# Three block ends without a GpSimd drain, a down projection as one fp32 product, and stores issued one tile later, in a three-stage attention and mixture-of-experts kernel

## The chip, the cores and the metric

The kernel runs on one core of a Trainium2 chip. The metric is the device time of one execution in microseconds (us), lower is better. Engines are named as in the profile: PE (TensorE matmuls), PEld (its weight loads), DVE (VectorE), ACT (ScalarE), POOL (GpSimd), SP (SyncE); a name with a q (POOLq, SPq) is the engine's instruction queue: its branches, drains, semaphore and DMA-issuing instructions.

## The reference

2,048 tokens (32 x 64) of width 256, all in float32. First cross attention with 32 query heads of width 8 over 8 key/value heads (keys and values are the same tensor `ctx`), then a mixture of 64 experts with inner width 64, the best 8 per token, and a shared expert:

```python
x = x + attention(layernorm(x), ctx, ctx)
h = layernorm(x)
shared = (silu(h @ shared_gate.T) * (h @ shared_up.T)) @ shared_down.T
shared = sigmoid(h @ shared_expert_gate.T) * shared
top_vals, top_idx = top_k(softmax(h @ router.T), 8)
top_vals = top_vals / sum(top_vals)
for each expert e of 64:                     # gate_up (128, 256), down (256, 64)
    g, u = split(h @ gate_up[e].T)
    out += ((silu(g) * u) @ down[e].T) * (weight of e in the token's top 8, else 0)
x = x + out + shared
```

## The kernel before

The program has three stages, each an `nc.Block` in which the five engines run their own instruction lists; semaphores (`Steps` counts them by round and name) order them. A block ends with a barrier over the five engines, ahead of which POOL executes a drain.

**route** (L115 on) works through T = 16 tiles of 128 tokens in T + LAG = 20 rounds; `now(s, n)` gives the tile that is n steps behind in round s. Tile by tile it computes attention scores on PE (L430) with their maxima on DVE (L551), transposes (L448), exponentials on ACT (L336), the value product (L501), the layer norms (L544 is the shift of the first one; L598 that of the second), the router's logits, the shared expert, the top 8, and each token's place in the list of each of its experts (`pos`, L636). POOL then copies every token's row 8 times into the lists in DRAM by indirect DMAs (L748, 8 per tile, from a ring of UR = 4 rows). Ahead of them POOL writes constants (L712 to L739); DVE turns one of them, `base`, into two bf16 halves (L557, a cast, and L559).

The weights are loaded in the same stage. `w_gu` (128 partitions) comes in 16 pieces. The down weights are 64 x 256 per expert: `w_dn` has 128 partitions, the upper 64 of which hold a second copy's low part. SP loads both copies of a piece of four experts (128 x 1024, 512 KB) into one of two buffers `dn_in` (L273, two pieces at the start and then one per round), ACT casts it to fp32r in `w_dn` (L357) and DVE subtracts that from the loaded piece in the rows 64 to 127 (L651). The load of piece c waits for the subtraction of piece c - 2.

**experts** (L755 on) works on 192 tiles of 128 rows, each of one expert, in a pipeline LAG = 4 tiles deep. SP reads the expert's rows (L828, a ring of U = 8), PE transposes them (L859), multiplies with `w_gu` (L867), ACT makes the silu (L894), DVE the product `hid`, written twice side by side (L927), PE transposes it (L853) so that both copies of the 64 inner columns lie on 128 partitions, DVE makes its fp32r value `hid_hi` (L912) and the rest `hid_lo` (L921), and PE multiplies both with `w_dn` (L876 and L877). ACT copies the result out of PSUM (L900), and POOL scatters it by an indirect DMA (L810). Registers with each tile's expert and rows are loaded by SP and PE for up to 24 tiles (FETCH) at a time.

**combine** (L941 on) has 16 tiles of 128 tokens. SP loads the 8 expert results of each token in two halves of 512 KB (L972, a ring `got` of U = 4 tiles). ACT makes 5 diagonal matrices with the weights (L981), PE sums 5 of the 8 results with them (L1001, fp32, each in two records), DVE adds the other three and x (L1025, L1028, L1031, L1034), and ACT issues the store (L986, the last one L988). ACT's order is written out: in step s the five diagonals of tile s, then the wait for DVE's sum of tile s - 1 and its store. `diag` has two buffers, so those of tile s wait for PE's sum of tile s - 2.

Of the kernel before, what the change touches and what calls it, by code (L numbers as in the profile page):

```python
# [5 lines left out]
F32 = mybir.dt.float32  # L6
# [8 lines left out]
P = 128  # L15
# [74 lines left out]
def moe_block(nc, x, keys_in, vals_in, gate_up, down, shared_in, shared_down, out):  # L90
    lists = nc.dram_tensor("lists", [E * CAP, ROW], F32).ap()
    results = nc.dram_tensor("results", [N * TOPK, C], F32).ap()
    x_tiles = x.rearrange("(n b) s c -> (b s) n c", b=2)
    out_tiles = out.rearrange("(n b) s c -> (b s) n c", b=2)
    with ExitStack() as ctx:
        def sb(name, shape, dt=F32):
            return ctx.enter_context(nc.sbuf_tensor(name, shape, dt))

        keep = dict(
            w_gu=sb("w_gu", [P, E, CH, P]),  # L100
            w_dn=sb("w_dn", [P, E, C], F32R),
            acc=sb("acc", [P, T, C]),
            ident=sb("ident", [P, P]),
            weights=sb("weights", [P, T, TOPK]),
            esum=sb("esum", [P, T]),
            tile_row=sb("tile_row", [1, TILES], I32),
            tile_exp=sb("tile_exp", [1, TILES], I32),
            tile_exp_f=sb("tile_exp_f", [P, TILES]),
        )
        route(nc, keep, lists, x_tiles, keys_in, vals_in, gate_up, down, shared_in, shared_down)  # L110
        experts(nc, keep, lists, results)
        combine(nc, keep, results, out_tiles)


def route(nc, k, lists, x_tiles, keys_in, vals_in, gate_up, down, shared_in, shared_down):  # L115
# [3 lines left out]
    with ExitStack() as ctx:  # L119
        def sb(name, shape, dt=F32):  # L120
            return ctx.enter_context(nc.sbuf_tensor(f"route_{name}", shape, dt))
# [26 lines left out]
        dn_in = [sb(f"dn_in{u}", [P, EC, C]) for u in range(2)]  # L148
# [67 lines left out]
        dn_loaded = [sem(f"dn_loaded{u}") for u in range(2)]  # L216
# [35 lines left out]
        act_dn = Steps(sem("act_dn"), "high")  # L252
        dve_dn = Steps(sem("dve_dn"), "low")
# [3 lines left out]
        block = ctx.enter_context(nc.Block())  # L257
# [3 lines left out]
        split = [0] + [1] * T + [0] * (LAG - 1)  # L261
        chunks = [list(range(sum(split[:s]), sum(split[:s + 1]))) for s in range(T + LAG)]
# [6 lines left out]
        def _(sp):  # L269
            def down_rows(c):  # L270
                if c >= 2:
                    sp.wait_ge(*dve_dn.past(c - 2, "low"))
                sp.dma_start(dn_in[c % 2][:, :, :], down[:, c * EC:(c + 1) * EC]).then_inc(dn_loaded[c % 2], 16)  # L273
# [3 lines left out]
            for s in range(T):  # L277
                for c in chunks[s + 1]:
                    if s >= 1:
                        down_rows(c)  # L280
                u = s % 2
                if s >= 2:
                    sp.wait_ge(*pe_t.past(s - 2, "t3"))
                for j in range(4):
                    sp.dma_start(keys[u][32 * j:32 * j + 32, :, j, :], keys_in[s, 32 * j:32 * j + 32]
                                 ).then_inc(key_in[u], 16)
                if s >= 2:
                    sp.wait_ge(*pe_v.past(s - 2, "weighed"))
                sp.dma_start(vals[u][:, :, :, :], vals_in[s]).then_inc(val_in[u], 16)
                if s == 0:  # L290
                    sp.dma_start(w_fs[:, :, :], shared_in).then_inc(small_in, 16)
                    sp.dma_start(w_sd[:, :], shared_down).then_inc(small_in, 16)
# [12 lines left out]

        @block.scalar
        def _(act):
# [33 lines left out]
            for s in range(T + LAG):  # L341
# [189 lines left out]
        def _(dve):  # L531
# [29 lines left out]
            for s in range(T + LAG):  # L561
# [142 lines left out]
        def _(pool):  # L704
# [36 lines left out]

            for e in range(T):
# [12 lines left out]
def experts(nc, k, lists, results):  # L755
# [3 lines left out]
    with ExitStack() as ctx:  # L759
# [16 lines left out]
        hid_hi = [sb(f"hid_hi{u}", [P, P], F32R) for u in range(2)]  # L776
        hid_lo = [sb(f"hid_lo{u}", [P, P], F32R) for u in range(2)]
# [11 lines left out]
        passed = sem("passed")  # L789
        loaded = [sem(f"loaded{u}") for u in range(U)]  # L790
# [7 lines left out]
        dve_t = Steps(sem("dve_t"), "high", "low")  # L798
# [3 lines left out]
        block = ctx.enter_context(nc.Block())  # L802
# [35 lines left out]
        def _(pe):  # L838
# [6 lines left out]
            def step(s, u):  # L845
# [3 lines left out]
                if live(s, 3, TILES):  # L849
                    pe.wait_ge(*dve_h.past(s - 3, "hid"))  # L850
                    if later(s, 5):
                        pe.wait_ge(*dve_t.past(s - 5, "low"))
# [18 lines left out]
                if live(s, 4, TILES):  # L871
                    pe.wait_ge(*dve_t.past(s - 4, "low"))
# [3 lines left out]
                    pe.matmul(ps_o[b][:, :], hid_hi[b][:, :], w, start=True, stop=False)  # L876
                    pe.matmul(ps_o[b][:, :], hid_lo[b][:, :], w, start=False, stop=True).then_inc(*pe_o.up("o"))  # L877
# [27 lines left out]
        def _(dve):  # L905
            def step(s, u):
                b = u % 2
                if live(s, 3, TILES):
# [3 lines left out]
                    dve.tensor_copy(hid_hi[1 - b][:, :], ps_h[1 - b][:, :]).then_inc(*dve_t.up("high"))  # L912
# [6 lines left out]
                if live(s, 3, TILES):  # L919
                    dve.wait_ge(*dve_t.past(s - 3, "high"))  # L920
                    dve.tensor_tensor(hid_lo[1 - b][:, :], ps_h[1 - b][:, :], hid_hi[1 - b][:, :].bitcast(F32),  # L921
                                      ALU.subtract).then_inc(*dve_t.up("low"))
# [19 lines left out]
def combine(nc, k, results, out_tiles):  # L942
    acc, weights, ident = k["acc"], k["weights"], k["ident"]
    with ExitStack() as ctx:
# [15 lines left out]
        block = ctx.enter_context(nc.Block())  # L960
# [14 lines left out]
        def _(act):  # L975
            act.wait_ge(*divided.past(0, "weights"))
            for s in range(T):
# [6 lines left out]
                if s >= 1:  # L984
# [86 lines left out]
```

## Time and profile before

| what | us |
|---|---|
| median of 3 runs | 546.72 (546.58 to 549.18) |
| the profiled execution's own time | 548.84 |
| its span in the profile | 546.9 |
| PE busy | 438.9 (80%) |
| DVE busy | 353.9 (65%) |
| ACT busy | 321.3 (59%) |
| POOL busy | 321.1 (59%) |
| route, until the first load of experts is issued | 226.1 |
| experts, until the first load of combine is issued | 490.5 |

The span is from the first to the last instruction in the profile; the own time of the same execution is 1.9 us more, and lies 2.1 us above the median. In a timeline row the first number is the start in us from the span's start, the second the time in us from the start of the row's first instruction to the end of its last; then engine, line, operation, what is written and read, and in brackets how long the engine had been idle and what released it. In a windows row each engine has its busy time and the number of its instructions; PEclk is the share of full speed granted to TensorE (0.5 is 1.2 GHz, 1.00 is 2.4 GHz).

### The profile page before, as it was taken

The numbers are of one execution on the slowest core, as the hardware profiler recorded it, in microseconds if no ns is written. First come the engines' busy times: TensorE is split into PE (matmuls) and PEld (weight loads), VectorE is DVE, ScalarE is ACT, GpSimd is POOL, SyncE is SP. The second block draws the span as 40 slices with busy tenths as digits, with TensorE's granted clock in tenths as the row PEclk, the third lists the DMA queues.
The fourth block names the chain that finished last, engine by engine and source line by source line (L and its number), as shares of the span: only waits on it lengthen the run. The fifth ranks groups of instructions, "written<-read, shape, count | busy, mean of one in ns | idle before, by whom it ended". The sixth has DMA issues, their size and how long they took to land. (4 is left out here: it accounts for less than half of the span.)

```text
span 546.9 us, 15349 instructions
## 1 busy us (share of the span) xinstructions
PE 438.9 (80%) x2918; PEld 328.0 (60%) x2919; DVE 353.9 (65%) x1706; ACT 321.3 (59%) x986; POOL 321.1 (59%) x346
## 2 busy tenths in 40 slices
PE   2789999999998642398999989998998998707876
PEld 1345444444444321297888888887888888605654
DVE  4647877777777443086777777777777776613664
ACT  2446675676766431176777767776776777504453
POOL 4001777777777767057777777777777777710000
PEclk9969999999999765599999999999999999957999
DMA  8755776888887323466666666666666554009995
GB/s 290 275 173 196 240 249 212 296 272 308 277 286 266 112 98 107 114 176 200 191 192 204 184 200 190 184 200 183 188 192 194 171 145 108 0 13 362 401 396 212
DMA packets 72641, 112.93 MB, mean 206 GB/s; under 512 B 13002, under 2 KB 56218, under 8 KB 72608
## 3 DMA queue, kind: packets, MB, share of 16 engines
q1 hardware_dynamic: 53360, 74.21, 44.4%
q0 software_dynamic: 15360, 34.66, 17.4%
q10 hardware_dynamic: 3888, 3.67, 2.0%
q8 instruction: 15, 0.25, 0.2%
q14 instruction: 18, 0.15, 0.1%
HBM read 66.85 MB, written 54.00 MB: 221 GB/s over the span
## 5 line engine op out<-in xcount | busy, mean ns | idle before, releaser
L810 POOL DMA_INDIRECT results<-experts_made,experts_goes x192 | 187.0, 974 | 75.2 <-DVE experts_junk L915 31.3
L748 POOL DMA_INDIRECT lists<-route_row,route_pos x128 | 128.0, 1000 | 84.2 <-DVE acc L637 47.8
L867 PE MATMUL experts_ps_gu<-w_gu,experts_rows_t 128*128 x768 | 125.8, 287 | 0.0
L867 PEld LDWEIGHTS experts_ps_gu<-w_gu,experts_rows_t 128*128 128x128 f32 x768 | 101.5, 192 | 5.2 <-issue 1.1
L889 ACT COPY experts_rows_t<-experts_ps_t 128x256 f32<-128x256 f32 x192 | 71.7, 374 | 43.9 <-PE experts_ps_t L859 43.9
L859 PE MATMUL experts_ps_t<-ident,experts_rows 128*128 128x128 f32 x384 | 75.0, 278 | 15.6 <-DMA experts_rows<-lists 15.6
L900 ACT COPY experts_made<-experts_ps_o 128x256 f32<-128x256 f32 x192 | 71.4, 372 | 25.5 <-PE experts_ps_o L877 16.3
L876 PE MATMUL experts_ps_o<-w_dn,experts_hid_hi 128*128 x192 | 73.0, 380 | 6.1 <-DVE experts_hid_lo L921 4.6
L430 PE MATMUL route_ps_s<-route_keys,route_q_t 128*128 128x512 f32 x128 | 66.1, 641 | 3.1 <-DVE route_mx L551 2.2
L853 PE MATMUL experts_ps_h<-ident,experts_hid 128*128 128x128 f32 x192 | 53.3, 278 | 13.2 <-DVE experts_hid_lo L921 4.2
L1001 PE MATMUL combine_ps<-got,diag 128*128 128x256 f32 x160 | 40.6, 406 | 27.0 <-DMA got<-results 19.2
L912 DVE CAST experts_hid_hi<-experts_ps_h 128x128 fp32r<-128x128 f32 x192 | 55.6, 290 | 9.7 <-issue 5.8
L927 DVE TENSOR_TENSOR experts_hid<-experts_silu,experts_ps_gu 128x128 f32<-128x128 f32 x192 | 53.7, 280 | 10.7 <-ACT experts_silu L894 6.9
L936 DVE TENSOR_SCALAR experts_goes<-experts_goes_f 128x1 int32<-128x1 f32 x192 | 29.0, 151 | 45.8 <-DMA results<-experts_made,experts_goes 44.3
L859 PEld LDWEIGHTS experts_ps_t<-ident,experts_rows 128*128 128x128 f32 x384 | 47.3, 142 | 18.2 <-DMA experts_rows<-lists 16.4
L894 ACT ACTIVATE experts_silu<-experts_ps_gu 128x64 f32<-128x64 f32 x192 | 42.9, 223 | 23.8 <-PE experts_ps_gu L867 8.6
L921 DVE TENSOR_TENSOR experts_hid_lo<-experts_ps_h,experts_hid_hi 128x128 fp32r<-128x128 f32 x192 | 54.8, 286 | 0.1
L877 PE MATMUL experts_ps_o<-w_dn,experts_hid_lo 128*128 x192 | 54.2, 282 | 0.0
L1001 PEld LDWEIGHTS combine_ps<-got,diag 128*128 128x128 f32 x160 | 30.6, 200 | 36.8 <-issue 19.2
L915 DVE SCALAR_TENSOR_TENSOR experts_junk<-experts_rows,tile_exp_f 128x8 f32<-128x8 f32 x192 | 42.3, 221 | 14.4 <-DMA experts_rows<-lists 14.2
L981 ACT ACTIVATE diag<-ident,weights 128x128 f32<-128x128 f32 x80 | 25.0, 389 | 39.7 <-DVE acc L1025 23.8
L336 ACT ACTIVATE route_probs<-route_ps_t 128x512 f32<-128x512 f32 x64 | 37.2, 589 | 17.8 <-PE route_ps_t L448 17.8
(136 smaller groups left out, 639.7 us busy)
## 6 DMA issues: line engine op xcount, KB each, us to landing
experts_rows<-lists SPq DMA_DIRECT2D x192, 136.0 KB
got<-results SPq DMA_DIRECT2D x32, 512.0 KB, 7.4
lists<-route_filler SPq DMA_DIRECT2D x8, 1088.0 KB, 6.1
route_dn_in<-in_down SPq DMA_DIRECT2D x16, 512.0 KB
w_gu<-in_gate_up SPq DMA_DIRECT2D x16, 512.0 KB
results<-experts_made,experts_goes POOLq DMA_INDIRECT x192
route_keys<-in_keys SPq DMA_DIRECT2D x64, 32.0 KB
route_vals<-in_vals SPq DMA_DIRECT2D x16, 128.0 KB, 2.2
```

The costliest lines, as they stand in the source:

```text
L430: pe.matmul(ps_s[i % 2][:, :], q_t[b % 2][:, n, 2 * h:2 * h + 2, :], keys[b % 2][:, n, :, :].rearrange("p j t -> p (j t)"), start=True, st ...
L748: pool.indirect_dma_start(out=lists, out_offset=bass.IndirectOffsetOnAxis(ap=pos[u][:, j:j + 1], axis=0), in_=row[u][:, :], in_offset=None ...
L810: pool.indirect_dma_start(out=results, out_offset=bass.IndirectOffsetOnAxis(ap=goes[u][:, 0:1], axis=0), in_=made[u][:, :], in_offset=None ...
L859: mm = pe.transpose(ps_t[b][:, c, :], rows[u % U][:, c * P:(c + 1) * P], ident[:, :])
L867: mm = pe.matmul(ps_gu[1 - b][:, :], rows_t[1 - b][:, c, :], w_gu_flat[:, bass.ds(e + c * P if c else e, P)], start=c == 0, stop=c == CH - 1)
L876: pe.matmul(ps_o[b][:, :], hid_hi[b][:, :], w, start=True, stop=False)
L877: pe.matmul(ps_o[b][:, :], hid_lo[b][:, :], w, start=False, stop=True).then_inc(*pe_o.up("o"))
L889: nc.scalar.copy(rows_t[b][:, :, :], ps_t[b][:, :, :]).then_inc(*act_t.up("t"))
L900: nc.scalar.copy(made[v][:, :], ps_o[b][:, :]).then_inc(*act_o.up("o"))
L912: dve.tensor_copy(hid_hi[1 - b][:, :], ps_h[1 - b][:, :]).then_inc(*dve_t.up("high"))
L921: dve.tensor_tensor(hid_lo[1 - b][:, :], ps_h[1 - b][:, :], hid_hi[1 - b][:, :].bitcast(F32), ALU.subtract).then_inc(*dve_t.up("low"))
L1001: mm = pe.matmul(ps[b][:, :], diag[b][:, j - FIRST, :], got[u][:, j, :], start=j == FIRST, stop=j == TOPK - 1)
```

## The change

All three blocks are built with `no_gpsimd_drain=True`: POOL executes no drain at their ends; the barrier stays. The down weights are loaded once, into rows 0 to 63 of `w_dn` (64 x 1024, 256 KB a piece, four pieces in each of the first four rounds), with neither cast nor subtraction; POOL sets rows 64 to 127 to zero after its last constant; SP waits for the pieces at the end of the stage. The experts stage makes one fp32 product with `hid_t`, whose upper rows are zero, in place of `hid_hi` and `hid_lo`. In the last stage the store of tile s - 2 follows the diagonals of tile s. The diff, cut to its core:

```diff
-            w_dn=sb("w_dn", [P, E, C], F32R),
+            w_dn=sb("w_dn", [P, E, C]),
...
-        block = ctx.enter_context(nc.Block())
+        block = ctx.enter_context(nc.Block(no_gpsimd_drain=True))
...
             def down_rows(c):
-                if c >= 2:
-                    sp.wait_ge(*dve_dn.past(c - 2, "low"))
-                sp.dma_start(dn_in[c % 2][:, :, :], down[:, c * EC:(c + 1) * EC]).then_inc(dn_loaded[c % 2], 16)
+                sp.dma_start(w_dn[0:I, c * EC:(c + 1) * EC, :], down[:, c * EC:(c + 1) * EC]).then_inc(dn_loaded, 16)
...
                     sp.dma_start(w_sd[:, :], shared_down).then_inc(small_in, 16)
-                    for c in chunks[1]:
+                    sp.wait_ge(const_fill, 1)
+                if s < 4:
+                    for c in range(4 * s, 4 * s + 4):
                         down_rows(c)
-                    sp.wait_ge(const_fill, 1)
...
             sp.wait_ge(gu_loaded, T * 16)
+            sp.wait_ge(dn_loaded, T * 16)
...
-                for n in chunks[s]:
-                    act.wait_ge(dn_loaded[n % 2], n // 2 * 16 + 16)
-                    nc.scalar.copy(w_dn[:, n * EC:(n + 1) * EC, :], dn_in[n % 2][:, :, :]).then_inc(*act_dn.up("high"))
...
-                for n in chunks[s]:
-                    dve.wait_ge(*act_dn.past(n, "high"))
-                    rest = w_dn[I:P, n * EC:(n + 1) * EC, :]
-                    dve.tensor_tensor(rest, dn_in[n % 2][I:P, :, :], rest.bitcast(F32), ALU.subtract
-                                      ).then_inc(*dve_dn.up("low"))
...
+            for n in range(4):
+                pool.memset(w_dn[I:P, n * E // 4:(n + 1) * E // 4, :], 0.0).then_inc(dn_clear, 1)
+            pool.wait_ge(dn_clear, 4)
...
-                    pe.matmul(ps_o[b][:, :], hid_hi[b][:, :], w, start=True, stop=False)
-                    pe.matmul(ps_o[b][:, :], hid_lo[b][:, :], w, start=False, stop=True).then_inc(*pe_o.up("o"))
+                    pe.matmul(ps_o[b][:, :], hid_t[b][:, :], w, start=True, stop=True).then_inc(*pe_o.up("o"))
...
+            for u in range(2):
+                dve.memset(hid_t[u][I:P, :], 0.0).then_inc(cleared, 1)
+            dve.wait_ge(cleared, 2)
...
-                    dve.tensor_copy(hid_hi[1 - b][:, :], ps_h[1 - b][:, :]).then_inc(*dve_t.up("high"))
+                    dve.tensor_copy(hid_t[1 - b][0:I, :], ps_h[1 - b][0:I, :]).then_inc(*dve_t.up("copy"))
...
-                    dve.tensor_tensor(hid_lo[1 - b][:, :], ps_h[1 - b][:, :], hid_hi[1 - b][:, :].bitcast(F32),
-                                      ALU.subtract).then_inc(*dve_t.up("low"))
...
+            def store(n):
+                act.wait_ge(*summed.past(n, "both"))
+                act.dma_start(out_tiles[:, n, :], acc[:, n, :]).then_inc(stored, 16)
...
-                if s >= 1:
-                    act.wait_ge(*summed.past(s - 1, "both"))
-                    act.dma_start(out_tiles[:, s - 1, :], acc[:, s - 1, :]).then_inc(stored, 16)
-            act.wait_ge(*summed.past(T - 1, "both"))
-            act.dma_start(out_tiles[:, T - 1, :], acc[:, T - 1, :]).then_inc(stored, 16)
+                if s >= 2:
+                    store(s - 2)
+            for s in range(T - 2, T):
+                store(s)
...
-        down=np.concatenate([w["down_proj"].transpose(2, 0, 1)] * 2),
+        down=w["down_proj"].transpose(2, 0, 1),
```

Three places show how instructions move. On POOL, between the last constant and the first scatters, before (`upto` is the last constant):

```order
L738 MEMSET route_upto 64x64
L739 AFFINE_SELECT route_upto<-route_upto 64x64 [waits route_chain]
L748 DMA lists<-route_row,route_pos 139264x272 [waits route_act_d,route_dve_c,route_dve_p]
L748 DMA lists<-route_row,route_pos 139264x272 x7
L748 DMA lists<-route_row,route_pos 139264x272 [waits route_act_d,route_dve_c,route_dve_p]
```

and with the change (its line numbers are its own):

```order
L723 MEMSET route_upto 64x64
L724 AFFINE_SELECT route_upto<-route_upto 64x64 [waits route_chain]
L728 MEMSET w_dn 64x4096 x4
L737 DMA lists<-route_row,route_pos 139264x272 [waits route_dve_c,route_act_d,route_dve_p,route_dn_clear]
L737 DMA lists<-route_row,route_pos 139264x272 x7
```

Four memsets of 64 x 4096 stand between them. On DVE at the start of the rounds, before (from the first norm's shift to the first maxima of the second tile):

```order
L544 SCALAR_TENSOR_TENSOR route_shift<-route_mean,route_rstd 128x4 [waits route_act_ln,route_dve_ln]
L557 CAST route_base<-route_base_f 128x64 [waits route_const_rank]
L559 TENSOR_TENSOR route_base<-route_base_f,route_base 64x64 [waits route_dve_base]
L536 BN_STATS route_stats<-acc 128x6 [waits route_x_in1,route_const_q]
...
L544 SCALAR_TENSOR_TENSOR route_shift<-route_mean,route_rstd 128x4 [waits route_act_ln,route_dve_ln]
L651 TENSOR_TENSOR w_dn<-route_dn_in,w_dn 64x1024 [waits route_act_dn]
L551 TENSOR_REDUCE route_mx<-route_ps_s 128x8 [waits route_pe_m,route_pe_s]
L551 TENSOR_REDUCE route_mx<-route_ps_s 128x8 [waits route_pe_s] x3
```

and with the change:

```order
L534 SCALAR_TENSOR_TENSOR route_shift<-route_mean,route_rstd 128x4 [waits route_act_ln,route_dve_ln]
L547 CAST route_base<-route_base_f 128x64 [waits route_const_rank]
L549 TENSOR_TENSOR route_base<-route_base_f,route_base 64x64 [waits route_dve_base]
L526 BN_STATS route_stats<-acc 128x6 [waits route_x_in1,route_const_q]
...
L534 SCALAR_TENSOR_TENSOR route_shift<-route_mean,route_rstd 128x4 [waits route_act_ln,route_dve_ln]
L541 TENSOR_REDUCE route_mx<-route_ps_s 128x8 [waits route_pe_m,route_pe_s]
L541 TENSOR_REDUCE route_mx<-route_ps_s 128x8 [waits route_pe_s] x3
```

The cast and what follows it keep their order; the subtraction between the shift and the maxima is gone. On ACT at the end of combine, before:

```order
L981 ACTIVATE diag<-ident,weights 128x128 x4
L986 DMA out<-acc 128x256 [waits combine_summed]
L981 ACTIVATE diag<-ident,weights 128x128 [waits combine_pe_sum]
L981 ACTIVATE diag<-ident,weights 128x128 x4
L986 DMA out<-acc 128x256 [waits combine_summed]
L988 DMA out<-acc 128x256 [waits combine_summed]
```

and with the change:

```order
L973 ACTIVATE diag<-ident,weights 128x128 x4
L966 DMA out<-acc 128x256 [waits combine_summed]
L973 ACTIVATE diag<-ident,weights 128x128 [waits combine_pe_sum]
L973 ACTIVATE diag<-ident,weights 128x128 x4
L966 DMA out<-acc 128x256 [waits combine_summed] x3
```

Ahead of the last diagonals stands the store of tile 13 with the change, where that of tile 14 stood; three stores follow them instead of two.

## Rows read from the trace of the kernel before

**Rows 1.** The page's first part: busy time, share of the span, instructions

```profile
PE 438.9 (80%) x2918; PEld 328.0 (60%) x2919; DVE 353.9 (65%) x1706; ACT 321.3 (59%) x986; POOL 321.1 (59%) x346
```

**Rows 2.** Window at the second block's end: us, five engines, PEclk, DMA share, GB/s

```profile
484.00:490.00 6.00, 0.00 (x0) 0.00 (x0) 0.00 (x0) 0.00 (x0) 0.00 (x0) 0.50 0.00 0
```

**Rows 3.** The blocks' lines: instructions, min/median/max ns, first and last start

```profile
L119 POOLq DRAIN  x1: 2678/2678/2678, 221.3 to 221.3; - x1
...
L759 POOLq DRAIN  x1: 7087/7087/7087, 483.2 to 483.2; - x1
```

**Rows 4.** Lines L810 and L748, POOL's scatters, columns as in rows 3

```profile
L810 POOL DMA_INDIRECT results<-experts_made,experts_goes x192: 972/973/987, 235.9 to 480.8; - x192
...
L748 POOL DMA_INDIRECT lists<-route_row,route_pos x128: 955/961/1464, 51.5 to 218.6; - x128
```

**Rows 5.** Timeline of one expert tile on PE

```profile
332.66 0.38 PE L876 MATMUL experts_ps_o<-w_dn,experts_hid_hi 128*128 x1
...
333.00 0.27 PE L853 MATMUL experts_ps_h<-ident,experts_hid 128*128 128x128 f32 x1
...
333.74 0.38 PE L876 MATMUL experts_ps_o<-w_dn,experts_hid_hi 128*128 x1
```

**Rows 6.** Timeline of a late round of route

```profile
157.14 1.22 DVE L651 TENSOR_TENSOR w_dn<-route_dn_in,w_dn 64x1024 fp32r<-64x1024 f32 x1
...
157.72 1.46 POOL L748 DMA_INDIRECT lists<-route_row,route_pos  x1 [0.30 <-issue]
...
159.31 0.22 DVE L657 TENSOR_REDUCE route_nlmax<-route_lg 128x1 f32<-128x64 f32 x1 [0.95 <-ACT route_lg L409]
...
160.29 1.03 ACT L357 CAST w_dn<-route_dn_in 128x1024 fp32r<-128x1024 f32 x1
...
162.24 0.60 ACT L336 ACTIVATE route_probs<-route_ps_t 128x512 f32<-128x512 f32 x1 [0.91 <-PE route_ps_t L448]
```

**Rows 7.** Timeline, the wait ahead of POOL's last 16 scatters

```profile
199.47 0.95 POOL L748 DMA_INDIRECT lists<-route_row,route_pos  x1 [1.61 <-DVE route_pos L636]
```

**Rows 8.** Lines L714 and L715, memsets on POOL, columns as in rows 3

```profile
L714 POOL MEMSET route_keys<- x2: 953/955/957, 0.8 to 1.7; 128x1024 f32 x2
...
L715 POOL MEMSET route_mx<- x1: 527/527/527, 2.6 to 2.6; 128x512 f32 x1
```

**Rows 9.** Timeline of the first rounds

```profile
7.13 0.23 POOL L739 TENSOR_SCALAR_AFFINE_SELECT route_upto<-route_upto 64x64 bf16<-64x64 bf16 x1
...
8.16 0.18 DVE L557 CAST route_base<-route_base_f 128x64 bf16<-128x64 f32 x1
...
14.65 0.50 PEld L430 LDWEIGHTS route_ps_s<-route_keys,route_q_t 128*128 128x128 f32 x2 [1.66 <-DVE route_mx L551]
...
21.99 1.22 DVE L651 TENSOR_TENSOR w_dn<-route_dn_in,w_dn 64x1024 fp32r<-64x1024 f32 x1
...
23.99 2.48 PE L430 MATMUL route_ps_s<-route_keys,route_q_t 128*128 128x512 f32 x4 [2.17 <-DVE route_mx L551]
```

**Rows 10.** Timeline of DVE's L610 in two rounds

```profile
153.24 0.38 DVE L610 TENSOR_SCALAR route_picked<-route_marked 128x64 bf16<-128x64 f32 x1
...
163.72 0.19 DVE L610 TENSOR_SCALAR route_picked<-route_marked 128x64 bf16<-128x64 f32 x1
```

**Rows 11.** Window in the first rounds, columns as in rows 2

```profile
25.00:36.00 11.00, 9.53 (x39) 4.33 (x37) 5.43 (x9) 2.67 (x5) 0.00 (x0) 0.53 0.48 158
```

**Rows 12.** Windows of combine, columns as in rows 2

```profile
499.00:540.00 41.00, 33.31 (x140) 25.50 (x140) 23.74 (x56) 21.07 (x68) 0.00 (x0) 0.99 1.01 392
...
539.00:540.00 1.00, 1.00 (x6) 0.89 (x5) 0.31 (x1) 0.67 (x3) 0.00 (x0) 1.00 0.55 202
```

**Rows 13.** Timeline of combine's end

```profile
538.26 2.42 PE L1001 MATMUL combine_ps<-got,diag 128*128 128x256 f32 x10 [0.72 <-ACT diag L981]
...
539.34 1.57 ACT L981 ACTIVATE diag<-ident,weights 128x128 f32<-128x128 f32 x5 [1.13 <-DVE acc L1025]
...
540.96 2.43 PE L1001 MATMUL combine_ps<-got,diag 128*128 128x256 f32 x10 [0.28 <-ACT diag L981]
```

More of the change, by code:

```diff
@@ L147, in route @@
         vals = [sb(f"vals{u}", [P, 2, 4, 32]) for u in range(2)]
-        dn_in = [sb(f"dn_in{u}", [P, EC, C]) for u in range(2)]
         q_tok = sb("q_tok", [P, G, P])
@@ L215, in route @@
         val_in = [sem(f"val_in{u}") for u in range(2)]
-        dn_loaded = [sem(f"dn_loaded{u}") for u in range(2)]
+        dn_loaded = sem("dn_loaded")
+        dn_clear = sem("dn_clear")
         gu_loaded = sem("gu_loaded")
@@ L251, in route @@
         dve_p = Steps(sem("dve_p"), "placed", "top", "pos", "shared")
-        act_dn = Steps(sem("act_dn"), "high")
-        dve_dn = Steps(sem("dve_dn"), "low")
         pe_tab = Steps(sem("pe_tab"), "count", "ends", "row", "expert")
@@ L256, in route @@
                         "where", "where2", "where_r", "exp_f", "exp", "trow", "row")
-        block = ctx.enter_context(nc.Block())
+        block = ctx.enter_context(nc.Block(no_gpsimd_drain=True))
         LAG = 4
         later_norms = [(1, 2), (3,)]
-        split = [0] + [1] * T + [0] * (LAG - 1)
-        chunks = [list(range(sum(split[:s]), sum(split[:s + 1]))) for s in range(T + LAG)]
         parts = lists.rearrange("(n e r) c -> n r e c", n=8, r=CAP)
@@ L277, in _ @@
             for s in range(T):
-                for c in chunks[s + 1]:
-                    if s >= 1:
-                        down_rows(c)
                 u = s % 2
@@ L775, in experts @@
         hid = [sb(f"hid{u}", [P, 2, I]) for u in range(2)]
-        hid_hi = [sb(f"hid_hi{u}", [P, P], F32R) for u in range(2)]
-        hid_lo = [sb(f"hid_lo{u}", [P, P], F32R) for u in range(2)]
+        hid_t = [sb(f"hid_t{u}", [P, P]) for u in range(2)]
         made = [sb(f"made{u}", [P, C]) for u in range(U)]
@@ L789, in experts @@
         passed = sem("passed")
+        cleared = sem("cleared")
         loaded = [sem(f"loaded{u}") for u in range(U)]
@@ L797, in experts @@
         pe_h = Steps(sem("pe_h"), "h")
-        dve_t = Steps(sem("dve_t"), "high", "low")
+        dve_t = Steps(sem("dve_t"), "copy")
         pe_o = Steps(sem("pe_o"), "o")
@@ L801, in experts @@
         dve_to = Steps(sem("dve_to"), "sum", "goes")
-        block = ctx.enter_context(nc.Block())
+        block = ctx.enter_context(nc.Block(no_gpsimd_drain=True))
         @block.gpsimd
@@ L851, in step @@
                     if later(s, 5):
-                        pe.wait_ge(*dve_t.past(s - 5, "low"))
+                        pe.wait_ge(*dve_t.past(s - 5, "copy"))
                     pe.transpose(ps_h[1 - b][:, :], hid[1 - b][:, :, :], ident[:, :]).then_inc(*pe_h.up("h"))
@@ L871, in step @@
                 if live(s, 4, TILES):
-                    pe.wait_ge(*dve_t.past(s - 4, "low"))
+                    pe.wait_ge(*dve_t.past(s - 4, "copy"))
                     if later(s, 6):
@@ L918, in step @@
                         accum_out=goes_f[:, u:u + 1]).then_inc(*dve_to.up("sum"))
-                if live(s, 3, TILES):
-                    dve.wait_ge(*dve_t.past(s - 3, "high"))
-                    dve.tensor_tensor(hid_lo[1 - b][:, :], ps_h[1 - b][:, :], hid_hi[1 - b][:, :].bitcast(F32),
-                                      ALU.subtract).then_inc(*dve_t.up("low"))
                 if live(s, 1, TILES):
@@ L959, in combine @@
         stored = sem("stored")
-        block = ctx.enter_context(nc.Block())
+        block = ctx.enter_context(nc.Block(no_gpsimd_drain=True))
         by_tile = results.rearrange("(n p k) c -> n p k c", p=P, k=TOPK)
@@ L983, in _ @@
                 ins.then_inc(*act_diag.up("diag"))
-                if s >= 1:
-                    act.wait_ge(*summed.past(s - 1, "both"))
-                    act.dma_start(out_tiles[:, s - 1, :], acc[:, s - 1, :]).then_inc(stored, 16)
-            act.wait_ge(*summed.past(T - 1, "both"))
-            act.dma_start(out_tiles[:, T - 1, :], acc[:, T - 1, :]).then_inc(stored, 16)
+                if s >= 2:
+                    store(s - 2)
+            for s in range(T - 2, T):
+                store(s)
             act.wait_ge(stored, T * 16)
```

## The prediction

> **What bounds the kernel now.** The first view is the page's busy times [rows 1]: PE has the largest share, 80%, and no engine is near the whole span. Such shares average three stages with different limits, so I read each stage for what ends its waits.
>
> The windows at the block ends come first. For 6 us after 484 no engine has an instruction and the DMA engines move nothing [rows 2]. What runs there is in the rows of the blocks' lines [rows 3]: POOL's queue executes a drain of 7.09 us from 483.2 on, and at the end of route one of 2.68 us from 221.3. The barrier opens right behind each, so here a drain is worth its whole length.
>
> In experts, POOL makes 192 scatters from 235.9 to 480.8, one every (480.8 - 235.9) / 191 = 1.282 us, 0.97 busy and 0.3 between two [rows 4]. PE starts one tile 1.08 us after the last (332.66 to 333.74) [rows 5]: it has 0.2 us to spare, and POOL's queue sets the stage's time.
>
> In route, POOL starts its last two tiles' scatters after a wait of 1.61 us for a `pos` of DVE [rows 7] and ends 16 scatters of 0.96 us with 0.30 between them later [rows 4, 6], at 199.5 + 16 x 1.26 = 219.7. So the chain of tiles through PE, ACT and DVE sets the end of the rounds, not POOL. In a late round the two operations that the change removes lie beside that chain: behind L651 DVE is idle for 0.95 us, behind L357 ACT is idle for 0.91 us, each waiting for a result of the chain [rows 6].
>
> In combine the DMA engines are full from 499 to 540, then down to 0.55 in the last us: the loads of `got` set the time until about 539.6 [rows 12]. After that the last tiles count.
>
> **The change part by part.** The sum is made against the profiled execution, 548.84.
>
> Drains: -2.68 - 7.09 = **-9.8**. POOL waits for its scatters by semaphore before the drain in either block, so that what the next stage reads is in place without it.
>
> Loads of the down weights: half the bytes, off `dn_in`, cost 0. They are issued in the first four rounds and read only behind the end of route. SP issues 3 more of them ahead of the second tile's keys, but the bytes ahead of those keys stay about the same, since a piece has half the size. The rows don't show the effect of a late key; I leave 0 to +1 us for it.
>
> L357 and L651: 16 x 1.03 us of ACT and 16 x 1.22 us of DVE go. In the steady rounds this is worth 0, because both are covered by the idle times above; POOL's scatters get shorter (1.46 us beside L651 against a median of 0.96 [rows 4, 6]), but POOL then waits longer for `pos`. One of the 16 is on the chain: at 21.99 L651 stands between the shift and the first maxima, and PE waits 2.17 us for those maxima [rows 9]. Its 1.22 us go: **-1.2**.
>
> Memsets: POOL's memsets of 1024 and 512 columns take 0.955 and 0.527 us [rows 8], so 0.836 ns a column and 0.955 + 3072 x 0.000836 = 3.5 us for 4096; four take 14.1 us, from 7.36 (the end of L739) to 21.4. POOL's first scatter is at 51.5 [rows 4]: 30 us of cover, cost 0 on POOL. But DVE's cast L557 starts at 8.16 [rows 9], inside the first memset, and on this trace DVE's short single-input operations grow beside POOL's work: L610 takes 0.38 us in one round and 0.19 in another [rows 10]. DVE executes in order, and its maxima are waited for by PE already (1.66 us at 14.65 [rows 9]), so a late cast moves the whole chain. The bounds are 0 (no hold) and the end of the first memset: 7.36 + 3.5 - 8.16 = 2.7 us. I take the upper, **+2.7**, because L610 shows that such an operation is held and for the rest of what POOL is doing, and a memset is one long operation. The Trainium skill, page "SBUF — State Buffer", section "Who interferes with whom", speaks against the change here: a cast can take the ports that DVE shares with GpSimd, and the one that comes second is blocked until the other's instruction is over. By that rule the sum has this +2.7, without it 0.
>
> PE's clock: from 25 to 36 TensorE is granted 0.53, that is mostly 1.2 GHz, and is busy 9.5 of 11 us [rows 11]; before it stood still for 2.17 us [rows 9]. At 2.4 GHz this work would take some 4.4 us less, of which about 3.5 would show, as DVE's maxima lie between. The change alters the wait ahead of it (shorter by 1.2). I count 0, with -3.5 as one end.
>
> Experts: one fp32 product of 256 columns takes two records. Ten records in a row take 2.43 us in combine [rows 13], so (2.43 - 0.38) / 9 = 0.228 each and 0.456 for a product (0.38 is the usual time of one). Both fp32r products now take 0.34 (332.66 to 333.00 [rows 5]). PE's tile grows by 0.12 to 1.20 us, still under POOL's 1.28; DVE's L921 goes. Cost **0**. If that cover were gone, every 0.1 us of a tile would be 19 us.
>
> Combine: PE waits for ACT 0.72 and 0.28 us ahead of its last two tiles, and ACT waits 1.13 us for DVE's sum before the last diagonals [rows 13]. With the store one tile later that sum is not waited for. The last loads end at 539.6, so the last tile can start at most 1.4 us earlier; I take the sum of the two waits, **-1.0**. Behind it nothing changes: sums, one store.
>
> The sum: 548.84 - 9.8 - 1.2 + 2.7 - 1.0 = 539.5. The profiled execution lies 2.1 above the median, for which I see no cause in one stage; against the median it is **537.5**.
>
> **The rivals.**
> (A) The cast isn't held by the memset: no +2.7, so 534.8. For it: L610's growth could be something else. Against it: nothing else differs between its two rows but POOL's state.
> (B) With L651 gone, PE's wait before 25 is short enough for the clock to stay at 2.4 GHz: -3.5, so 534.0, or 531.3 along with A. For it: PE is idle for 2.17 us, and half of that goes. Against it: other idle times remain.
> (C) The other side: the cast never gets in between two memsets and is held until the fourth ends, at 21.4. That is 13.2 us instead of 2.7: 537.5 + 10.5 = 548.0, and with a second stretch at half the clock behind such a pause of PE (3.5) 551.5, slower than before. It decides from a hold of 12 us on. For it: POOL has the four queued back to back. Against it: POOL's queue leaves 0.3 us between scatters, and beside those L610 was late by no more than 0.2 us.
> (D) The drains don't bring their length, because the reads of lists or results wait for the same thing a moment later: 546.0. Against it: DMA is at 0 all the while [rows 2].
> (E) The fp32 product makes PE the bound of experts: with 1.33 us a tile, 0.05 x 192 = +9.6, so 547.1. For it: only 0.08 us of margin is left by my estimate, and waits for ACT and DVE lie inside a tile. Against it: combine's rows price the product on the same engine.
>
> **How the numbers follow.** Forecast as summed 0.45, A 0.18, B 0.15, C 0.07, D 0.07, E 0.04, anything else 0.04. The likeliest gives 537.5. The range goes from 532.0 (B with part of A) to 541.5 (the sum with a late key, 1 us, no gain in combine, 1, and 2 us of spread such as the runs before show); it leaves out C, D and E, 0.18 together. A measurement of this kernel can tell some 0.5%, 2.7 us, from no change. Faster than 544.0 are the forecast, A, B and most of the rest: 0.85. Within are D, E and the milder half of C: 0.11. Slower than 549.4 is C with the clock: 0.04.
>
> **What would show it.** In the profile of the changed kernel: no drain of POOL's queue above 0.1 us, and the first load of experts and of combine within a few us of POOL's last scatter; the memsets at 3.5 us each, the cast long or late until about 10.9; PE at 0.5 or 1.00 between 25 and 36; the rounds of route as long as before; scatters of experts still every 1.28 us, with a PE tile of 1.20; PE's last tile without a wait for ACT. The prediction is wrong if the cast ends after 12, if the scatters of experts come slower than every 1.29 us, or if the gaps at the block ends stay above 5 us.

## The result and the profile after

The changed kernel took 543.59 us (median of 20 runs, 538.58 to 547.66) against 546.94 of the kernel before (median of 20, 545.03 to 549.37): ratio 0.9932, 95% interval 0.9914 to 0.9950. It is 3.7 us faster by that ratio, where 9.4 were forecast, and lies outside the range given. The ratio leaves out three runs of the changed kernel that lie over 1.5% above its fastest (546.86 to 547.66).

The profiled execution, its own time 545.87, has a span of 542.7 where that of before has 546.9. The first part of its page:

```profile
PE 456.7 (84%) x2918; PEld 333.5 (61%) x2919; DVE 305.3 (56%) x1500; ACT 306.6 (57%) x970; POOL 330.2 (61%) x350
```

DVE and ACT have lost the work that was taken from them, 49 and 15 us of busy time [rows 1]; hardly any of that shows in the span. Read by stage (POOL's scatters and SP's first loads, in us from the span's start; the kernel before in brackets):

| boundary | after | before | difference of the piece |
|---|---|---|---|
| first scatter of route | 58.3 | 51.5 | +6.8 |
| last scatter of route | 224.9 | 218.6 | -0.5 |
| first load of experts | 229.7 | 226.1 | -2.7 |
| first scatter of experts | 239.8 | 235.9 | +0.3 |
| last scatter of experts | 485.5 | 480.8 | +0.8 |
| first load of combine | 488.0 | 490.5 | -7.1 |
| end | 542.7 | 546.9 | -1.7 |

The block ends give what the drains took [rows 3], 2.7 and 7.1 us, and combine gives 1.7. But 6.8 us are lost before the first scatter. The second block's line has no drain of POOL's queue any more; what is left of it there, beside semaphores of 17 ns, is:

```profile
L748 POOLq COMPARE_BRANCH  x1: 38/38/38, 487.6 to 487.6; - x1
```

The timeline of the first 60 us has two things that the one of before has not:

```profile
7.42 13.91 POOL L728 MEMSET w_dn<- 64x4096 f32 x4
...
8.33 2.65 DVE L547 CAST route_base<-route_base_f 128x64 bf16<-128x64 f32 x1
...
47.18 3.75 PE L420 MATMUL route_ps_s<-route_keys,route_q_t 128*128 128x512 f32 x4 [4.38 <-issue]
```

The cast takes 2.65 us instead of 0.18 [rows 9]: it ends at 10.98, where the first memset does. And PE stands still for 4.38 us ahead of scores at 47.18, then runs four matmuls in 3.75 us that take 1.9 to 2.0 in later rounds. The releaser reads "issue", that is, none that the profile knows. The instruction reads a tile's keys, here the fourth tile's. The last row below is SP's issue of them, the others are the weights that it issued just ahead:

```profile
32.27 2.41 SPq L267 DMA_DIRECT2D w_dn<-in_down  x4
34.73 1.76 SPq L289 DMA_DIRECT2D w_gu<-in_gate_up  x3
36.53 3.55 SPq L276 DMA_DIRECT2D route_keys<-in_keys  x4
```

Before these, from 31 to 32, the DMA share is 0.00: nothing of the earlier rounds is left in the queue. So what stands ahead of these keys is the loads of one round: the values of a tile, four pieces of the down weights and three of the gate and up weights. The windows say how fast the DMA engines were (from the left: PE, PEld, DVE, ACT, POOL, then PEclk, DMA share and GB/s):

```profile
8.00:12.00 4.00, 2.13 (x6) 1.25 (x7) 3.71 (x6) 1.32 (x3) 4.00 (x2) 1.00 1.13 260
12.00:16.00 4.00, 2.74 (x4) 0.65 (x2) 2.78 (x15) 0.92 (x5) 4.00 (x2) 1.00 1.03 209
...
44.00:48.00 4.00, 0.82 (x1) 0.50 (x2) 0.00 (x0) 0.00 (x0) 0.00 (x0) 0.78 1.07 221
48.00:52.00 4.00, 4.00 (x16) 1.67 (x18) 2.53 (x10) 0.00 (x0) 0.00 (x0) 0.50 1.01 287
```

The queue is full and moves 209 to 287 GB/s; from 36 to 40, with the keys on their way, it is 219. The first two windows in the kernel before:

```profile
8.00:12.00 4.00, 2.30 (x6) 1.42 (x7) 2.91 (x14) 1.59 (x4) 0.00 (x0) 1.00 1.10 332
12.00:16.00 4.00, 3.91 (x7) 1.34 (x6) 2.58 (x10) 1.93 (x4) 0.00 (x0) 1.00 1.02 408
```

It is as full, and moves 332 and 408. What differs in the loads is that the pieces of the down weights now go to 64 partitions and not to 128. The clock falls to 1.2 GHz after PE's pause (0.78, then 0.50).

In experts the scatters keep their pace, (485.5 - 239.8) / 191 = 1.286 us. PE's tile with the one product, on the timeline:

```profile
334.28 0.60 PE L865 MATMUL experts_ps_o<-w_dn,experts_hid_t 128*128 x2
334.72 0.27 PE L842 MATMUL experts_ps_h<-ident,experts_hid 128*128 128x128 f32 x1
...
335.49 0.60 PE L865 MATMUL experts_ps_o<-w_dn,experts_hid_t 128*128 x2
```

From product to product it is 1.21 us, and 0.44 from the product to the next transpose (0.34 before [rows 5]). In combine PE's last tile waits for its load and no longer for ACT:

```profile
536.98 1.99 PE L992 MATMUL combine_ps<-got,diag 128*128 128x256 f32 x8 [0.44 <-DMA got<-results]
```

### The profile page after: what moved, and what is told of

Its sections match the earlier page's. It is cut to its first block and busy times, and to the rows that moved or that the text cites. A ratio compares the mean times of both kernels' runs of the same rounds, so it can differ in the third digit from the quotient of the medians.

```text
span 542.7 us, 14915 instructions
## 1 busy us (share of the span) xinstructions
PE 456.7 (84%) x2918; PEld 333.5 (61%) x2919; DVE 305.3 (56%) x1500; ACT 306.6 (57%) x970; POOL 330.2 (61%) x350
## 3 DMA queue, kind: packets, MB, share of 16 engines
q0 software_dynamic: 15360, 34.66, 17.8%
## 5 line engine op out<-in xcount | busy, mean ns | idle before, releaser
L737 POOL DMA_INDIRECT lists<-route_row,route_pos x128 | 123.1, 962 | 81.5 <-DVE acc L627 38.1
L856 PE MATMUL experts_ps_gu<-w_gu,experts_rows_t 128*128 x768 | 120.8, 280 | 0.0
L865 PE MATMUL experts_ps_o<-w_dn,experts_hid_t 128*128 x384 | 115.4, 382 | 0.5 <-DVE experts_hid_t L904 0.2
L420 PE MATMUL route_ps_s<-route_keys,route_q_t 128*128 128x512 f32 x128 | 67.5, 653 | 8.5 <-issue 4.4
L865 PEld LDWEIGHTS experts_ps_o<-w_dn,experts_hid_t 128*128 128x128 f32 x384 | 58.2, 192 | 1.6 <-issue 1.6
L904 DVE COPY experts_hid_t<-experts_ps_h 64x128 f32<-64x128 f32 x192 | 54.2, 282 | 8.7 <-issue 5.9
L992 PE MATMUL combine_ps<-got,diag 128*128 128x256 f32 x160 | 41.0, 405 | 17.8 <-DMA got<-results 17.7
L541 DVE TENSOR_REDUCE route_mx<-route_ps_s 128x8 f32<-128x512 f32 x64 | 43.6, 683 | 9.7 <-PE route_ps_s L420 9.0
L420 PEld LDWEIGHTS route_ps_s<-route_keys,route_q_t 128*128 128x128 f32 x128 | 23.3, 202 | 33.1 <-issue 19.7
L907 DVE SCALAR_TENSOR_TENSOR experts_junk<-experts_rows,tile_exp_f 128x8 f32<-128x8 f32 x192 | 40.7, 212 | 3.9 <-DMA experts_rows<-lists 3.9
```

The source lines that it names most:

```text
L420: pe.matmul(ps_s[i % 2][:, :], q_t[b % 2][:, n, 2 * h:2 * h + 2, :], keys[b % 2][:, n, :, :].rearrange("p j t -> p (j t)"), start=True, st ...
L737: pool.indirect_dma_start(out=lists, out_offset=bass.IndirectOffsetOnAxis(ap=pos[u][:, j:j + 1], axis=0), in_=row[u][:, :], in_offset=None ...
L856: mm = pe.matmul(ps_gu[1 - b][:, :], rows_t[1 - b][:, c, :], w_gu_flat[:, bass.ds(e + c * P if c else e, P)], start=c == 0, stop=c == CH - 1)
L865: pe.matmul(ps_o[b][:, :], hid_t[b][:, :], w, start=True, stop=True).then_inc(*pe_o.up("o"))
L904: dve.tensor_copy(hid_t[1 - b][0:I, :], ps_h[1 - b][0:I, :]).then_inc(*dve_t.up("copy"))
L992: mm = pe.matmul(ps[b][:, :], diag[b][:, j - FIRST, :], got[u][:, j, :], start=j == FIRST, stop=j == TOPK - 1)
```

## The experiments

Two theories of the lost 6.8 us. **L**: the keys stand in SP's queue behind the four pieces a round, each of which holds the queue for long, and PE's pause brings the slow clock. **C**: it is the held cast, which shifts the chain, with what the clock does behind it. Each kernel below ran against the kernel before on the same chip; its median stands beside the ratio's interval. "First scatter" is that of route in its profiled execution.

**1. One piece a round** (in the changed kernel)

```diff
-                if s < 4:
-                    for c in range(4 * s, 4 * s + 4):
-                        down_rows(c)
+                down_rows(s)
```

> The changed kernel with one piece of the down weights loaded in each of the 16 rounds, as the kernel before does, instead of four in each of the first four. Theory L (the fifth tile's keys stand in SP's queue behind the many pieces; PE waited for them 4.4 us, until 47.2, and then ran at 1.2 GHz): first scatter of route at about 53.5 instead of 58.3, no wait of PE above 1 us there, 543.6 - 5 = 538.5. Rival C (the delay is the one that the held cast puts on the chain, with the slow clock from 11 to 21): first scatter still about 58, time 543.

Measured: 537.03 us, ratio 0.9833 (0.9797 to 0.9869); first scatter at 50.4. No wait for keys is left. L holds: 6.6 us of median come back, 5.4 by the two ratios. This kernel lands where the prediction had put the changed one (537.5); how far that is luck is said under the memsets below. The late keys are the fourth tile's, which the expectations of runs 1 and 10 call the fifth.

**2. Memsets behind the cast**, the pieces as in the changed kernel

```diff
+            pool.wait_ge(*dve_base.past(0, "low"))
             for n in range(4):
```

> The changed kernel with its four memsets of the down weights' upper rows behind DVE's cast of base: POOL waits for the two halves of base. Theory L: the cast takes 0.18 us again, the first maxima come 2.7 us earlier, but the keys come when the queue has moved the pieces ahead of them, so that the first scatter moves by less than 1 us: 543. Rival C: first scatter 3 to 6 us earlier, 538 to 541.

Measured: 542.45 us, ratio 0.9899 (0.9860 to 0.9937); first scatter at 57.9. The cast takes 0.19 us again, and PE simply waits longer for the same keys. It now waits for the second tile's keys too:

```profile
21.39 3.50 PE L420 MATMUL route_ps_s<-route_keys,route_q_t 128*128 128x512 f32 x4 [2.85 <-issue]
...
46.84 3.75 PE L420 MATMUL route_ps_s<-route_keys,route_q_t 128*128 128x512 f32 x4 [5.07 <-issue]
```

The later pause grows from 4.38 to 5.07 us and ends 0.34 us earlier. C wanted the first scatter 3 to 6 us earlier, and it came 0.4 earlier, so C fails: as long as the keys are late the cast's delay is paid out of their wait.

**3. Both edits**

> The changed kernel with both edits: one piece a round, memsets behind the cast. Theory L with the sum of the prediction's other steps: 546.9 - 9.8 (drains) - 1.7 (last stage) - 1.2 (subtraction off the chain) + 1 (experts, 191 scatters a little slower) = 535; first scatter at 50 to 51. Rival C: no better than the better one of the two edits alone.

Measured: 534.23 us, ratio 0.9764 (0.9735 to 0.9793); first scatter at 47.5. With the keys in time, the cast's hold, with what the clock does behind it, is worth 537.03 - 534.23 = 2.8 us.

**4. Rows of zeros loaded**, four pieces a round on 128 partitions, no memset (the diff's lines are shortened)

```diff
-                sp.dma_start(w_dn[0:I, c * EC:(c + 1) * EC, :], ...
+                sp.dma_start(w_dn[:, c * EC:(c + 1) * EC, :], ...
...
-            for n in range(4):
-                pool.memset(w_dn[I:P, ...
...
-        down=w["down_proj"].transpose(2, 0, 1),
+        down=np.concatenate([w["down_proj"].transpose(2, 0, 1), np.zeros((I, E, C), np.float32)]),
```

> The changed kernel without memsets: each piece is loaded onto 128 partitions, its upper 64 rows zeros from memory (512 KB instead of 256 KB), still four a round. Theory W (a piece on 64 partitions takes the queue as long as one of twice the bytes on 128: the windows show 209 to 260 GB/s at a full DMA share where pieces on 64 partitions pass, and 332 to 408 before): keys as late as in the changed kernel, fourth tile's scores near 47, the cast at 0.18 us, 543. If time goes by bytes: 4 MB more at 380 GB/s in the first four rounds, 11 us, keys later by up to that: 550.

Measured: 541.37 us, ratio 0.9906 (0.9877 to 0.9935); first scatter at 54.9. One of its windows:

```profile
12.00:16.00 4.00, 3.91 (x7) 1.32 (x5) 2.80 (x10) 0.99 (x3) 0.00 (x0) 1.00 1.02 408
```

From 20 to 24, as full, it moves 361. Twice the bytes a piece, and the second tile's scores start at 21.8 instead of 21.4, the fourth's at 45.4 instead of 46.8 (run 2, whose cast is free too). So a piece of 256 KB on 64 partitions holds the queue about as long as one of 512 KB on 128. The Trainium skill, page "SBUF — State Buffer", section "Door 1: The DMA port swizzle", says that partitions 0 to 63 reach 8 of 16 ports and get half the bandwidth. By that rule the rates here, 209 to 226 GB/s against 361 to 408, are as they should be; the trace agrees.

**5. The kernel before, blocks without the drain**

```diff
-        block = ctx.enter_context(nc.Block())
+        block = ctx.enter_context(nc.Block(no_gpsimd_drain=True))
```

> The kernel before with the three block ends built without the GpSimd drain and nothing else. Theory of the prediction: -2.7 and -7.1 us, first load of experts 4.8 us and of combine 2.6 us behind the start of POOL's last scatter: 546.5 - 9.8 = 536.7. Rival D (what the drain waited for is waited for elsewhere): above 543.

Measured: 535.62 us, ratio 0.9802 (0.9755 to 0.9850), -10.8 us by the ratio. The first loads come 4.8 and 2.5 us behind the start of the last scatters (7.5 and 9.7 before). The gain of 9.8 is within the interval, and rival D is out. Its profile also has the first rounds at full clock, worth 3.8 us (last section).

**6. The kernel before, later store**

```diff
-                if s >= 1:
-                    act.wait_ge(*summed.past(s - 1, "both"))
-                    act.dma_start(out_tiles[:, s - 1, :], acc[:, s - 1, :]).then_inc(stored, 16)
+                if s >= 2:
+                    store(s - 2)
```

> The kernel before with the store of tile s - 2 behind the diagonals of tile s and nothing else. Theory of the prediction: -1.0 us (545.5), the last tile's first product starts without a wait for ACT. The changed kernel's last stage was 1.7 us shorter: if all of that is the store, 544.8. Rival: nothing, the loads set the time, 546.5.

Measured: 545.19 us, ratio 0.9961 (0.9935 to 0.9986); combine takes 54.6 us instead of 56.4. That is 1.8 us by the profile and 0.8 to 3.6 us by the interval; the sum had 1.0.

**7. Small memsets** (run 1 with 16 of 64 x 1024 in place of four of 64 x 4096)

> The changed kernel with one piece of the down weights a round (as in the run before that took 537.0) and the upper rows cleared in 16 memsets of 64 x 1024 instead of four of 64 x 4096, at the same place. Theory of the lock (a cast waits for the end of the memset that runs when it comes, and gets in before the next): the cast takes at most 1 us instead of 2.8, and the time falls by 1.8 to 2.8 us, to 534.2 to 535.2. Rival C in small (the cast can't get in between memsets queued back to back): the cast is held until 21, 545 or more.

Measured: 534.05 us, ratio 0.9750 (0.9711 to 0.9789). The sixteen memsets take 14.39 us from 7.42 on. The cast:

```profile
8.42 0.89 DVE L545 CAST route_base<-route_base_f 128x64 bf16<-128x64 f32 x1
```

It is held for what is left of a memset of 0.94 us and ends at 9.31, 12 us before the last of a row queued back to back. That is the mechanism of the prediction, and rival C of the prediction is out.

**8. Product over 64 rows**, one piece a round, no memset, no zero rows

```diff
-                    w = w_dn_flat[:, bass.ds(expert(u, 4), C)]
-                    pe.matmul(ps_o[b][:, :], hid_t[b][:, :], w, start=True, stop=True)
+                    w = w_dn_flat[0:I, bass.ds(expert(u, 4), C)]
+                    pe.matmul(ps_o[b][:, :], hid_t[b][0:I, :], w, start=True, stop=True)
```

> The changed kernel with one piece a round, no memset at all, and the down product over 64 rows instead of 128 (no zero rows in either operand). Theory: the product's two records take as long with 64 rows as with 128, POOL's scatters still set the time of the stage, and the cast isn't held: the same as with both edits, 534.2 plus or minus 1. If a product over 64 rows is slower or its weights load slower, experts gets longer than 245.7 us from its first scatter to its last: above 536.

Measured: 583.44 us, ratio 1.0660 (1.0619 to 1.0701). The theory missed by 49 us. Experts took 295.2 us from its first scatter to its last instead of 245.7. PE's timeline:

```profile
333.85 0.70 PE L859 MATMUL experts_ps_o<-w_dn,experts_hid_t 64*128 x2
334.48 0.33 PE L836 MATMUL experts_ps_h<-ident,experts_hid 128*128 128x128 f32 x1
...
335.40 0.48 PE L859 MATMUL experts_ps_o<-w_dn,experts_hid_t 64*128 x1
```

The tile is 1.55 us (333.85 to 335.40), and 192 x 1.55 = 298. From the product to the next transpose it is 0.63 us instead of 0.44, with PEld idle for 0.33 before the transpose's weights on nothing that the profile shows; the rest of the longer tile lies ahead of the product. The product's own two records take 0.70 us instead of 0.60. So what costs is mostly time around a product over 64 rows that stands among instructions over 128. The Trainium skill, page "TensorEngine Tiling (Array Packing)", section "Tiling Modes", says that changing the tiling mode drains TensorE. The gaps fit that; that they are this drain is not shown, since no run has the 64 rows without the change.

**9. One piece a round with rows of zeros loaded, no memset** (runs 1 and 4 together)

> The changed kernel with one piece a round, each on 128 partitions with 64 rows of zeros from memory (512 KB), and no memset on GpSimd. It loads 4 MB more than the run with both edits (534.2). If a piece on 64 partitions holds the queue as long as one on 128, nothing is lost by that; the cast isn't held and no memset is there: 533 to 534. If the bytes count, 534 to 537.

Measured: 534.24 us, ratio 0.9774 (0.9747 to 0.9802); first scatter at 45.9. 4 MB more cost nothing that the medians show. Its first scatter comes 1.5 us before run 3's, its last 0.4 us behind; why the lead is lost on the way was not looked into.

**10. Two pieces a round in eight rounds**

> The changed kernel (memsets where they are) with two pieces in each of the first eight rounds instead of four in four. One a round took 537.0, four 543.6. The keys' wait should fall with the pieces that stand ahead of them: at most 1 us of wait for the fifth tile's keys, 537 to 539. If the four in a row matter for another reason (their issue by SP), half way, 540.

Measured: 538.50 us, ratio 0.9858 (0.9828 to 0.9888); one wait of 0.55 us for keys, at 41.14. The wait follows the number of pieces ahead: none with one, 0.55 us with two, 4.38 with four, beside three pieces of the gate and up weights a round each time.

**11. Four pieces a round, in rounds 4 to 7**

> The changed kernel with the sixteen pieces four a round, but in rounds 4 to 7, which load one piece of the gate and up weights instead of three. If what matters is the room of the queue in a round (four pieces that take as long as 512 KB each at 380 GB/s, 5.5 us, one more, 1.4, keys and values 0.7: 7.6 us in a round of 10.5), the time is that of one piece a round, 537. If four pieces in a row always delay the next keys, 540 or more.

Measured: 539.26 us, ratio 0.9893 (0.9855 to 0.9930). PE waits twice for keys, the second time for 1.77 us at 86.08:

```profile
63.11 1.95 PE L420 MATMUL route_ps_s<-route_keys,route_q_t 128*128 128x512 f32 x4 [1.57 <-issue]
```

It lies between the two expectations. The sum over a round (7.6 of 10.5 us) leaves something out: by now POOL's scatters run too. Between 50 and 63 us their queue takes 30.2% of the 16 DMA engines' time; between 31 and 43 in the changed kernel, where no scatter has started, it takes none. 30% of 13 us is 3.9 us, about 3.2 in a round of 10.5, and with it the sum is about 10.8 us and the round is full. That is an estimate from those shares; how the scatters' packets mix with the loads was not tested. From the first scatter (48.7) to the last (218.9) it is 3.4 us longer than in run 1, as much as the two waits.

**12. The kernel before, without drains and with the later store**

> The kernel before with the block ends without a drain and the later store, that is the change without its new product and loads. The two alone took 535.6 and 545.2 beside 547.0, stage by stage -9.8 and -1.8. If they add: 535. If the new product and loads are worth something once their two faults are taken away (534.0 to 534.2 in three runs, of which 1.7 us by the shorter chain of the first rounds): about 1 to 2 us slower than those, 535 to 536.

Measured: 534.84 us, ratio 0.9813 (0.9775 to 0.9852), as expected if the two add. But the ratio is no better than run 5's (0.9802), so that the later store adds to the gain of the drains is seen in the stage alone (combine takes 54.3 us, in run 5 56.3). The new product and loads with their faults mended (runs 3, 7, 9: 0.9750 to 0.9774) are 0.4 to 0.6% better than this; the intervals still touch. Those three are the best versions: about 12 to 14 us faster than before, and 9 to 10 faster than the changed kernel.

## Why the prediction was wrong

**The drains** (-9.8): right, in size and place.

**The loads of the down weights** (0, with 0 to +1 for a late key): this step failed. It said that "the bytes ahead of those keys stay about the same, since a piece has half the size". For the second tile's keys that count is right: two pieces of 512 KB stood ahead of them (two and not one, so SP issues two more, not three), and now four of 256 KB. But it counted bytes, and the queue's time goes by the partitions that a piece reaches as well (run 4): where the cast is free, these keys are 2.85 us late (run 2). For the later tiles it counted nothing. There one piece of 512 KB a round became four of 256 KB, which is twice the bytes and, since each holds the queue about as long as 512 KB did, by estimate four times the time. The fourth tile's keys came 4.38 us late for it, behind one round's loads. The cost is 6.6 us of median (5.4 by ratio, run 1): the wait at 47.18, and much of the rest the four matmuls at 1.2 GHz behind it. This is nearly the whole error: with one piece a round the kernel takes 537.03. None of the three signs of being wrong that the prediction named came (the cast ended at 10.98, the scatters came every 1.286 us, the gaps at the block ends are 4.8 and 2.5 us): none of them watched the keys.

**L651 and L357** (-1.2 and 0): right in kind. PE's wait for the maxima fell from 2.17 us to 1.18 (changed kernel, runs 3 and 9). The first scatter of run 9 (45.9) comes 1.7 us before that of run 5 (47.7), both without a slow stretch of the clock. By the last scatter 0.7 is left of it (214.2 against 214.9; 1.0 to 1.2 in runs 3, 7 and 8).

**The memsets** (+2.7): the hold is right, the price in part luck. 3.51 us each (3.5 forecast); the cast ended at 10.98 (about 10.9 forecast). What it costs hangs on the clock. PE's second four scores in the changed kernel and in run 11, which both have the hold:

```profile
17.01 3.78 PE L420 MATMUL route_ps_s<-route_keys,route_q_t 128*128 128x512 f32 x4 [2.27 <-DVE route_mx L541]
```

```profile
17.01 1.98 PE L420 MATMUL route_ps_s<-route_keys,route_q_t 128*128 128x512 f32 x4 [2.36 <-DVE route_mx L541]
```

They end at 20.8 and 19.0, in run 1 at 19.6 (2.60 us behind a pause of 2.39); in run 3, where the cast is free, PE doesn't pause and they end at 17.8. In run 11 the granted clock stays at 1.00 until 61, no keys are late before that, and the first scatter is 1.2 us behind run 3's (48.7 against 47.5). In run 1 the clock reads 0.78 and 0.50 from 16 to 24, and it is 2.9 us behind. So by these profiles the hold alone costs about 1.2 us (run 10: 2.0, of which 0.55 are late keys), and the slow clock that came behind it in run 1 makes the rest. The forecast let the whole hold through to the end and counted nothing for the clock behind it; that the median agrees (2.8 us, runs 1 and 3), and with it that run 1 lands at the forecast, is in part luck. With nothing done against late keys, freeing the cast gives 1.1 us (run 2). The ground it gave was thin too: L610, its proof that such an operation is held, runs beside a scatter in both of its rows (scatters at 152.67 and 163.28), and only one of them is long.

**PE's clock** (0, with -3.5): in the changed kernel's profile the clock is 1.00 from 25 to 36, as rival B had it, and a slow stretch came later, behind the late keys. The step didn't see that the stretch at 1.2 GHz is not the same in every execution. See the last section.

**Experts** (0): right. PE's tile is 1.21 us (1.20 forecast), and the scatters keep their pace: from first to last 244.9 to 246.7 us with the new product over 128 rows, 244.9 to 245.8 with the old ones. But PE is now busy for 49.5 of the 50 us from 250 to 300 (46.2 before).

**Combine** (-1.0): the mechanism is right: PE's last tile waits for its load and not for ACT. The size isn't settled: 1.7 us in the changed kernel and 1.8 in run 6, but over the twelve profiles with the later store the stage takes 54.3 to 56.5 us (run 7 has the 56.5, with PE waiting for loads), against 56.3 and 56.4 in the two without.

**The sums of the rivals.** D is given as 546.0, but 537.5 + 9.8 is 547.3. And with 0.07, 0.04 and half of 0.07, D, E and the milder half of C make 0.145, not 0.11.

## What to carry to other kernels

Price a load by the time that it holds the queue, with the rate that loads onto as many partitions have in a trace, round by round, and ask for each small load behind it when it is due: here half the bytes on half the partitions took as long. A long GpSimd memset kept DVE's cast until it ended; put it behind the cast, or cut it up. When a term comes out right in the total, look whether its mechanism has the size too (the memsets, above). A gain and a loss can cover each other (run 2), so undo suspects together as well as one by one.

## What had not been expected

**A product over 64 rows among others over 128** costs a tile 0.34 us more (1.55 against 1.21) and the kernel 49 us (run 8). The zero rows look like waste, and with them PE's tile is short.

**The first rounds come in more than one version.** Runs 5 and 12 have route's instructions just as the kernel before, but their first scatters are at 47.7 and 49.1 and not at 51.5. A window of the kernel before, and the same of run 5:

```profile
28.00:32.00 4.00, 3.20 (x21) 1.57 (x22) 1.91 (x2) 0.89 (x2) 0.00 (x0) 0.50 0.00 0
```

```profile
28.00:32.00 4.00, 3.29 (x26) 1.49 (x24) 3.31 (x6) 2.02 (x3) 0.00 (x0) 1.00 0.41 81
```

Behind a pause of PE of 2.17 us in the one and 2.10 in the other, the clock fell to 1.2 GHz in one and stayed at 2.4 in the other, worth 3.8 us. In run 12, behind 2.01 us, it reads 0.57 from 24 to 28 and 1.00 after that. Such a choice in some executions would account for a good part of the spread of the kernel before (545.0 to 549.4) and of run 5 (534.6 to 541.2). The record has the mean granted clock of every execution, and there the two go together: among 17 of the kernel before, run beside run 5, the fastest (543.93 us) has 0.937 and the slowest (551.14) 0.919, and the slowest of run 5 (541.16) has 0.927 where its others have 0.939 to 0.946. Runs 3 and 9, with a pause of 1.18 us, spread over 2.2 and 1.3 us only and lie at 0.941 to 0.949. It doesn't hold for every kernel: in run 1, 536.19 us has 0.941 and 539.97 has 0.943. That the clock differs in the first rounds and not elsewhere is argued, not shown.

**A window's 1.00 can stand beside slow matmuls.** In the changed kernel the windows from 16 to 24 read 1.00, and yet the four scores at 17.01 take 3.78 us, as at 1.2 GHz (3.75 at 47.18), where run 11's take 1.98. So in the first 20 us the matmuls' own times say more than that column; why they differ is not known.
